# Three batches woven in straight code, the transposed adjacency loaded, and row sums from TensorE

### What is the reference?

```python
# layer 0, per batch; H = 1024
agg = epsilon * x + adj @ x
h   = silu(rmsnorm(agg @ W1 + b1, rms_weight))
x   = layernorm(x + h @ W2 + b2)
# layer 1: adj_hat = adj + I; d = sum(adj_hat, -1) ** -0.5
x   = layernorm(x + relu(((d[:, None] * adj_hat * d[None, :]) @ x) @ W.T + b))
# layer 2
x   = layernorm(x + relu(x @ weight[:D] + (adj @ x) @ weight[D:] + bias))
# layer 3: dinv = where(sum(adj, -1) != 0, 1 / sum(adj, -1), 0), then a scan over the 512 nodes
...
```

### Which lines change?

- The host gives the adjacency already transposed, [batch, 128, 4, 512], and it is loaded straight into adjT; the untransposed one is not loaded by graph_layers, and the 16 transpositions and 4 evacuations per batch are gone.
- The row sums come from 16 TensorE products per batch, each with a 128x128 tile of adjT as weights and a column of ones; ScalarE copies the four columns of sums to rs_all.
- The hardware loops are replaced by straight code over 34 steps. In step i TensorE does layer 0 of batch i, layers 1 and 2 of batch i - 1 and the last feature transposition of batch i - 2.
- The hidden tiles alternate between the PSUM banks HP and G. The relu and its residual are one VectorE instruction for four tiles, and layer 0 makes both its outputs from the unnormalized sum.

Lines left out are marked "...". The helpers of TensorE (aggregate, hidden, out0, out1, out2, features) do the same products as before with waits of their own.

```diff
-        adj_in = [sb(f"adj_in{s}", [P, NT, N]) for s in range(2)]
-        x_in = [sb(f"x_in{s}", [P, NT, D]) for s in range(2)]
-        adjT = [sb(f"adjT{s}", [P, NT, N]) for s in range(2)]
-        dsave = [sb(f"dsave{s}", [P, NT, P]) for s in range(2)]
-        xa = [sb(f"xa{s}", [P, NT, D]) for s in range(2)]
-        xs = [sb(f"xs{s}", [P, NT, D]) for s in range(2)]
-        agg = [sb(f"agg{s}", [P, DC, N]) for s in range(2)]
-        xT = [sb(f"xT{s}", [P, DC, N]) for s in range(2)]
-        x3Tb = [sb(f"x3Tb{s}", [P, DC, N]) for s in range(2)]
+        x_in = [sb(f"x_in{k}", [P, NT, D]) for k in range(2)]
+        adjT = [sb(f"adjT{k}", [P, NT, N]) for k in range(2)]
+        dsave = [sb(f"dsave{k}", [P, NT, P]) for k in range(2)]
+        xa = [sb(f"xa{k}", [P, NT, D]) for k in range(3)]
+        xs = sb("xs", [P, NT, D])
+        agg = [sb(f"agg{k}", [P, DC, N]) for k in range(2)]
+        xT = sb("xT", [P, DC, N])
+        x3Tb = [sb(f"x3Tb{k}", [P, DC, N]) for k in range(2)]
...
+            for i in range(NB + 2):
+                first, later, last = stages(i)
+                if last:
+                    store(i - 2)
+                if i + 2 < NB:
+                    sp.wait_ge(g_full[0], 2 * i + 2)
+                    sp.wait_ge(res_done, i + 1)
+                    load_x(i + 2)
+                if later and i + 1 < NB:
+                    sp.wait_ge(g_full[2], 2 * (i - 1) + 2)
+                    load_adjT(i + 1)
...
+            def degrees(b):
+
+                pe.wait_ge(ld_adjT[b % 2], 16 * (b // 2 + 1))
+                from_step(t_evac, t_at["d", b])
+                for t in range(NT):
+                    for m in range(NT):
+                        last = nc.tensor.matmul(T[0][:, t:t + 1], adjT[b % 2][:, m, t * P:t * P + P], ones[:],
+                                                start=(m == 0), stop=(m == NT - 1))
+                last.then_inc(t_full, 2)
...
+            degrees(0)
+            for i in range(NB + 2):
+                first, later, last = stages(i)
+                if first:
+                    aggregate0(i)
+                if last:
+                    pe.wait_ge(x_done[2], i - 1)
+                    features(("x3", i - 2), xa[(i - 2) % 3])
+                if later:
+                    aggregate1(i - 1)
+                if first:
+                    hidden(i, 0)
+                if later:
+                    out1(i - 1)
+                if first:
+                    hidden(i, 1)
+                    hidden_transposes(i, 0)
+                    hidden(i, 2)
+                    out0(i, 0)
+                    hidden_transposes(i, 1)
+                if later:
+                    pe.wait_ge(x_done[1], i)
+                    features(("x2", i - 1), xa[(i - 1) % 3])
+                    aggregate2(i - 1)
+                if first:
+                    hidden_transposes(i, 2)
+                    out0(i, 1)
+                    hidden(i, 3)
+                if later:
+                    out2(i - 1)
+                if i + 1 < NB:
+                    degrees(i + 1)
+                if first:
+                    hidden_transposes(i, 3)
+                    out0(i, 2)
+                    out0(i, 3)
+                if i == NB:
+                    pe.wait_ge(rs_done, NB)
+                    pe.wait_ge(t_evac, t_at["rs"])
+                    nc.tensor.transpose(T[0][0:NT * NB, 0:P], rs_all[:].rearrange("p t b -> p (t b)"),
+                                        ident[:]).then_inc(t_full, 2)
...
+            def degrees(b):
+
+                act.wait_ge(t_full, t_at["d", b] + 2)
+                nc.scalar.activation(rs_all[:, :, b], T[0][:, 0:NT], ACT.Copy).then_inc(rs_done, 1)
+                act.wait_ge(rs_done, b + 1)
+                act.sem_inc(t_evac, 2)
...
+                if first:
+                    evac_g(0, i, agg[0])
+                if last:
+                    if i - 2 >= 2:
+                        act.wait_ge(out_T[i % 2], 64 * ((i - 2) // 2))
                     for c in range(DC):
...
+                        evac_t(("x3", i - 2), c, x3Tb[i % 2][:, c, :])
+                if later:
+                    evac_g(1, i - 1, agg[1])
+                if first:
+                    square(i, 0)
+                    silu(i, 0)
+                    square(i, 1)
+                    square(i, 2)
+                    silu(i, 1)
+                if later:
                     for c in range(DC):
...
+                        evac_t(("x2", i - 1), c, xT[:, c, :])
+                    evac_g(2, i - 1, agg[1])
+                if first:
+                    silu(i, 2)
+                    square(i, 3)
+                if i + 1 < NB:
+                    degrees(i + 1)
+                if first:
+                    silu(i, 3)
...
+            def norm(layer, b):
+                pool.wait_ge(mv_done[layer], b + 1)
+                step(nc.gpsimd.tensor_scalar(ve[layer][:], mv[layer][:, :, 1], LN_EPS, None, ALU.add))
+                ins = nc.gpsimd.tensor_tensor(rstd[layer][:], ve[layer][:], mhalf[:], ALU.pow)
+                if layer == 0:
+                    step(ins)
+                    ins = nc.gpsimd.tensor_tensor(sc[:], rstd[0][:], dg[:, b % 2, :], ALU.mult)
+                ins.then_inc(rstd_done[layer], 1)
+
+            def degree(b):
+                step(nc.gpsimd.tensor_scalar(rs1[:], rs_all[:, :, b], 1.0, None, ALU.add))
+                step(nc.gpsimd.tensor_tensor(dg[:, b % 2, :], rs1[:], mhalf[:], ALU.pow))
...
+            diag_eps(0)
+            for i in range(NB + 1):
+                first, later, _ = stages(i)
+                if later:
+                    norm(0, i - 1)
+                if first:
+                    diag_one(i)
+                    degree(i)
+                if later:
+                    diag_plain(i - 1)
+                if first:
+                    rms(i, 0)
+                    rms(i, 1)
+                if later:
+                    norm(1, i - 1)
+                if first:
+                    rms(i, 2)
+                    rms(i, 3)
+                if i + 1 < NB:
+                    diag_eps(i + 1)
+                if later:
+                    norm(2, i - 1)
...
-                def row_sums(s):
-                    dve.wait_ge(ld_adj[s], 16 * it + 16)
...
-                    nc.vector.reduce_sum(rs[:, s, :], adj_in[s][:], AX_X).then_inc(rs_done, 1)
-                    dve.wait_ge(rs_done, it * 2 + s + 1)
-                    step(nc.vector.tensor_copy(rs_all[:, :, 2 * it + s], rs[:, s, :]))
...
+            def add_relu(layer, b):
+                dve.wait_ge(o_evac[layer], 4 * b + 4)
+                step(nc.vector.scalar_tensor_tensor(out=xa[b % 3][:], in0=tmp[:], scalar=0.0, in1=xa[b % 3][:],
+                                                    op0=ALU.max, op1=ALU.add))
+
+            def normalize(layer, b):
+                dve.wait_ge(rstd_done[layer], b + 1)
+                if layer == 0:
+                    for t in range(NT):
+                        ins = nc.vector.tensor_scalar(xs[:, t, :], xa[b % 3][:, t, :], mv[0][:, t, 0:1], sc[:, t:t + 1],
+                                                      ALU.subtract, ALU.mult)
+                        if t == NT - 1:
+                            ins.then_inc(xs_done, 1)
+                for t in range(NT):
+                    ins = nc.vector.tensor_scalar(xa[b % 3][:, t, :], xa[b % 3][:, t, :], mv[layer][:, t, 0:1],
+                                                  rstd[layer][:, t:t + 1], ALU.subtract, ALU.mult)
+                    if t == NT - 1:
+                        ins.then_inc(x_done[layer], 1)
...
+                c = i - 1
+                if later:
+                    add_out0(c, 3)
+                if last:
+                    normalize(2, i - 2)
+                if later:
+                    normalize(0, c)
+                if first:
+                    residual0(i)
+                    hidden(i, 0)
+                if later:
+                    for t in range(NT):
+                        take_out(1, c, t)
+                if first:
+                    rms_scale(i, 0)
+                if later:
+                    add_relu(1, c)
+                if first:
+                    hidden(i, 1)
+                if later:
                     settle()
...
+                    statistics(1, c, range(NT))
+                if first:
+                    hidden(i, 2)
+                    rms_scale(i, 1)
+                if later:
+                    normalize(1, c)
+                if first:
+                    rms_scale(i, 2)
+                    add_out0(i, 0)
+                    add_out0(i, 1)
+                    hidden(i, 3)
+                if later:
+                    take_out(2, c, 0)
+                    take_out(2, c, 1)
+                if first:
+                    rms_scale(i, 3)
+                if later:
+                    take_out(2, c, 2)
+                    take_out(2, c, 3)
```

(293 more changed lines are left out.)

385 lines of the change are left out of this document (35 added, 350 removed).

### What does the profiler show before the change?

The page is one execution under the profiler, slowest core; times in us unless marked ns, Lnnn a source line. Parts: engine busy times, 40 slices in busy tenths (PEclk is TensorE's granted clock), DMA queues, the critical chain, the costliest instruction groups (busy, mean ns, idle before and its releaser), DMA issues. The chain is left out here.

```text
span 4693.3 us, 117480 instructions
## 1 busy us (share of the span) xinstructions
PE 4176.4 (89%) x45025; PEld 3052.9 (65%) x45025; DVE 2336.4 (50%) x8878; ACT 1635.7 (35%) x4667; POOL 1493.6 (32%) x3044
## 2 busy tenths in 40 slices
PE   7989999899889998899875989899898989989896
PEld 4556565556556555556554777777777777777775
DVE  3444444544444444444441555555555555555555
ACT  2221222222222222122211554454545445454555
POOL 1111111111111111111111555545454554545455
PEclk9999999999999999999997999999999999999998
DMA  2111111101110111111116121121203012120211
GB/s 84 30 40 36 36 31 31 45 27 31 31 45 31 40 31 31 37 35 31 31 33 212 31 77 33 40 76 40 75 25 91 25 60 56 41 75 25 85 30 25
DMA packets 270842, 222.18 MB, mean 47 GB/s; under 512 B 170256, under 2 KB 230352, under 8 KB 269392
## 3 DMA queue, kind: packets, MB, share of 16 engines
q1 hardware_dynamic: 248400, 182.69, 13.3%
q0 software_dynamic: 5120, 16.78, 1.5%
q10 hardware_dynamic: 16896, 16.78, 1.1%
HBM read 165.58 MB, written 50.63 MB: 46 GB/s over the span
## 5 line engine op out<-in xcount | busy, mean ns | idle before, releaser
L239 PE MATMUL O<-w,hT 128*128 128x256 f32 x2048 | 466.1, 381 | 25.9 <-ACT hT L333 25.9
L239 PEld LDWEIGHTS O<-w,hT 128*128 128x128 f32 x2048 | 386.5, 190 | 125.6 <-issue 77.3
L222 PE MATMUL HP<-w,agg 128*128 128x512 f32 x1024 | 456.9, 594 | 12.1 <-ACT agg L338 12.1
L519 DVE TENSOR_TENSOR hb<-HP,b1r 128x512 f32<-128x512 f32 x256 | 176.8, 691 | 450.8 <-PE HP L222 450.8
L812 PE MATMUL A<-xz,wh_iou 128*64 128x64 f32 x4096 | 291.5, 234 | 100.5 <-DVE xz L1222 74.6
L338 ACT ACTIVATE agg<-G 128x512 f32<-128x512 f32 x192 | 114.7, 597 | 743.2 <-PE G L203 743.2
L812 PEld LDWEIGHTS A<-xz,wh_iou 128*64 128x64 f32 x4096 | 205.4, 136 | 239.3 <-DVE xz L1222 190.3
L1014 ACT ACTIVATE A<-A,bias 128x32 f32<-128x32 f32 x512 | 134.0, 262 | 631.5 <-PE A L812 631.5
L452 POOL TENSOR_SCALAR ve<-mv 128x4 f32<-128x4 f32 x96 | 21.9, 228 | 1017.8 <-DVE mv L553 1017.8
L222 PEld LDWEIGHTS HP<-w,agg 128*128 128x128 f32 x1024 | 187.0, 190 | 224.3 <-issue 222.8
L812 PE MATMUL Z<-xz,wh_iou 128*64 128x64 f32 x8192 | 326.6, 222 | 0.0
(11 more groups left out here) (137 smaller groups left out, 9010.2 us busy)
## 6 DMA issues: line engine op xcount, KB each, us to landing
adj_in<-in_adj SPq DMA_DIRECT2D x32, 1024.0 KB, 5.5
pairs<-pairs_dv SPq DMA_DIRECT2D x64, 448.0 KB
x_in<-in_x SPq DMA_DIRECT2D x32, 512.0 KB, 6.4
x<-xa SPq DMA_DIRECT2D x32, 512.0 KB, 3.0
state<-x ACTq DMA_DIRECT2D x32, 512.0 KB, 10.1
newrows<-in_adj_cols SPq DMA_DIRECT2D x32, 512.0 KB, 3.9
sel<-in_adj_cols SPq DMA_DIRECT2D x32, 512.0 KB, 3.7
out<-newrows POOLq DMA_DIRECT2D x64, 256.0 KB, 4.1
```

Of the source, the lines that this page charges most:

```text
L222: last = nc.tensor.matmul(HP[q][:], agg[s][:, c, t * P:t * P + P], w1[:, c, q * 512:q * 512 + 512], start=(c == 0), stop=(c == DC - 1))
L239: last = nc.tensor.matmul(O[t % 2][:, 0:D], lhsT, rhs, start=(k == 0), stop=(k == len(pairs) - 1))
L519: nc.vector.tensor_tensor(hb[t % 2][:, q * 512:q * 512 + 512], HP[q][:], b1r[:, q * 512:q * 512 + 512], ALU.add).then_inc(h_evac, 1)
```

### How long did it take before?

| | |
|---|---|
| median of 3 runs | 4694.37 us (4693.1 to 4695.51) |
| the profiled execution | 4695.09 us, span 4693.3 us |
| granted TensorE clock, mean of the span | 0.969 |
| busy over the span | PE 4176.4 us (89%), DVE 2336.4 (50%), ACT 1635.7 (35%), POOL 1493.6 (32%) |
| graph layers on TensorE | from 20.05 us to about 2450 us |
| PE busy in 1000 to 1153 us | 140.03 us of 153 us, granted clock 0.96 |
| first work of the scan on TensorE | 2496.55 us |

### Faster or slower?

The kernel now needs 3.5% less time.

The changed kernel takes 4526.23 us, median of 4 runs (4519.99 to 4537.72); the kernel before took 4693.74 us on the same occasions. The ratio is 0.9646, with a 95% interval of 0.9626 to 0.9666: 167.5 us less.

A forecast was written before the change was run, and what follows sets the result against it. TensorE was taken to bound the graph layers: 77 + 31 x 72 + 52 - 2 ends them at about 2359 us instead of 2449, 90 us less, with the scan unchanged. Forecast 4603 us, range 4565 to 4648.

The forecast's parts named there:

- the first step: Start of the graph layers, without overlap: aggregation from about 22 us, end at about 77 us.
- the drain: Layers 1 and 2 of the last batch alone, with four VectorE chains exposed: about 52 us.
- the count of columns: TensorE's work per batch at 1.68 ns a column: 40,960 columns, 68.7 us, plus 2,048 in adjacency transpositions, 3.4 us.
- the 3.9 us: Remainder of a 76.0 us batch in the kernel before: waits and the half-clock work of TensorE after them.
- the 72.0 us of the forecast: Length of one steady step of the changed kernel's graph layers, about 72.0 us.
- The 52 ns a record: Busy time of the scan's 64-column records, used to estimate the row sums' 32 records at about 1.7 us.
- That TensorE bounds the layers: In the graph layers TensorE is the limit; VectorE, about half busy, isn't near one.
- no VectorE chain reaches it in the steady steps: With layer 0 of another batch behind each long VectorE chain, no such chain reaches TensorE in steady steps.
- The waits that stay: TensorE's remaining waits in a step: about 1 us behind the row sums and some 0.5 us of small waits.
- The wait behind the row sums' copy: The next transposition on TensorE waits until ScalarE has copied the row sums: about 1 us.

### Why the direction was right and the size wrong

**The main cause of the 167.5 us is TensorE's waits, covered by another batch.** A kernel that is woven like the changed one but has 16 transpositions per batch in the place of the row sums, so TensorE's work as before (it leaves the row sums out of the computation), needed 66.6 us a batch where the kernel before needed 76.0. The 9.4 us are 5.7 us of idle time (6.5 to 0.74) and 3.6 us of busy time (69.5 to 65.9), the same work at a granted clock of 1.00 for 0.96. The row sums on TensorE then gave 3.0 us of it back, which leaves 6.4 us a batch or 205 us in 32; the first step and the drain, where nothing is woven, gave back some 37 us of them. With the weave alone undone the changed kernel took 5123.22 us instead of 4526.23. Written out as straight code alone, the kernel before gained 25.8 us, so about 0.8 of the 9.4 us a batch belong to that.

The change also took work off VectorE and ScalarE. The old order with that work alone removed was not run, so its share isn't measured; the traces leave it little room. In the kernel before, the two long waits (4.44 and 3.83 us a pair) end a chain of VectorE in which no row sum stands: those run later, from 1082.30 us. The wait for ScalarE's copies of the transposed adjacency is 0.25 us a pair. And the lighter VectorE of the changed kernel still keeps TensorE waiting 6.86 and 7.02 us in the drain, where no other batch covers it.

**The step that failed is the count of columns: it priced a transposition like a product.** The prediction counted 40,960 columns a batch at 1.68 ns, 68.7 us, with each of the 48 transpositions of 128 columns at 0.21 us. A float32 product leaves two records and a transposition one. In the kernel before, eight products of 256 columns stand as "x16" and take 3.45 us from start to start:

```profile
1017.32 3.62 PE L239 MATMUL O<-w,hT 128*128 128x256 f32 x16
1020.77 1.89 PE L239 MATMUL O<-wg,agg 128*128 128x256 f32 x8
```

Eight transpositions stand as "x8" and take 0.87 us. At 0.108 us each the same count gives 63.6 us; the kernel with transpositions in the place of the row sums shows 64.1 (65.9 less 1.7). So waits and low clock had cost 10.2 us of a batch before (76.0 less 64.1 and 1.7) and not 3.9, and that was what the weave could bring back. The record counts stood in the timeline before the change and weren't used. Its busy time contradicts the 3.9 us too: 140.03 of 153 us are 6.5 us of idle time a batch, before any slow work.

**The row sums on TensorE cost; they didn't save.** The prediction took 3.4 us a batch off for the transpositions and put 1.7 us on for the row sums. It is the other way round: 16 transpositions are 16 records of 0.108 us, 1.7 us, and the 16 products are 32 records of about 0.11 us, 3.5 us. In the kernel before, though, the adjacency of one batch in two was transposed behind the wait of 3.83 us, and in the pair read here it took 3.57 us, twice the 1.7:

```profile
1083.67 3.77 PE L193 MATMUL T<-ident,adj_in 128*128 128x128 f32 x16
1087.24 7.34 PE L203 MATMUL G<-adjT,x_in 128*128 128x512 f32 x16
```

On top comes the clock. In two steps of three the granted clock of the stretch from the row sums to the next batch is 0.87. In one of the two the last 32 records take 8.60 us instead of 6.91; in the other they take 7.55, and the eight transpositions ahead of them are 0.83 us slower. Over the 30 steps that is 1.1 us a step: 68.8 us busy, and 67.7 when the same products were taken against 128 equal columns of ones, which kept the clock at 1.00. Against the 72.0 us of the forecast (68.7 of products and transpositions, 1.7 of row sums, 1.5 of waits), a step so measured 64.1 us, 3.6 of row sums (67.7 less 64.1), 1.1 of clock and 0.74 idle: 69.6 us.

**The row sums were mis-sized as well.** The 52 ns a record came from the scan, whose weight tiles are 64 columns wide; the adjacency's are 128 wide. The Trainium skill, TensorE: Matmul & The Clock Gate, section LDWEIGHTS, puts a weight load at the number of its columns over 1.2 in ns, whatever the rows: an estimate of 53 ns for 64 columns and 107 ns for 128. By that rule the weights set the pace of a one-column product, and the trace agrees: 3.63 us for 32 records of one column is 0.113 us each, and with 128 columns of ones they took 3.73 us.

**What held.** That TensorE bounds the layers, and that no VectorE chain reaches it in the steady steps. The waits that stay were forecast too high: 1.5 us a step, and 0.74 were measured. The wait behind the row sums' copy was forecast at 1 us and is 0.40. The first step was forecast to end at 77 us and ended at 79.67; the drain was forecast at 50 us (52 less 2) and took 48 up to the last transposition (2231.2 to 2279.3). The miss is the step. The layers ended 80 us before the forecast (2279 for 2359): 30 steps of 69.6 us instead of 72.0 make 73 us of it, and the last step, which has no row sums to take, was 64.3 us and makes 8. That the total missed by only 77 us is partly luck: the transpositions were priced 4.6 us a step too high and the waits 0.8, while the row sums were 1.9 us too low and the clock behind them, 1.1 us, was missing.

The Trainium skill, Perfetto Trace Analysis, section Transposes, asks for the transpose operation instead of a standard matmul, as it skips the arithmetic. The traces here agree on the time: 0.108 us for the transposition of a float32 tile of 128 columns against 0.216 us for a product of 128 columns (half of 3.45 us over eight products of 256).

### What carries over to other kernels?

When TensorE bounds a stretch but shows a clock below 1.00 and a few long waits per round, as here (0.96, and waits of 4.44 and 3.83 us a pair), weave another batch behind each chain: the waits come back twice, as idle time and as the slow work behind them (5.7 and 3.6 us a batch here). Price TensorE work from rows of its own kind, from start to start, and count records: a transposition is one, a float32 product two, and tiles of 64 weight columns say nothing of tiles of 128. A product with one column cost nearly as much as one with 128 (3.63 and 3.73 us for 16 of them), so summing with ones isn't cheap on TensorE. VectorE was half idle; whether the sums would have cost less there was not run.

### What wasn't expected of the hardware

The clock fell without a long idle gap. In the changed kernel TensorE is busy all the time but 0.74 us a step, yet the granted clock is 0.87 in two of three stretches of this kind (the row sums to the next batch's aggregation):

```profile
1044.00:1055.84 11.84, 11.44 (x73) 10.56 (x72) 4.71 (x13) 1.26 (x3) 3.15 (x4) 1.00 0.00 0
1112.35:1125.88 13.53, 13.12 (x74) 11.74 (x72) 4.71 (x13) 1.26 (x3) 3.15 (x4) 0.87 0.00 0
1182.39:1195.70 13.31, 12.91 (x73) 11.83 (x72) 4.71 (x13) 1.37 (x3) 3.15 (x4) 0.87 0.01 1
```

What the engine did before it fell to the 1.2 GHz level was 3.6 us of one-column products and a wait of 0.41 us. With 128 columns in their place the drop was gone, though the wait was not, and the kernel took 4489.17 us, 37 us less; with 16 transpositions in their place it was gone too. In the first four steps the stretch was slow each time (0.77 in the first three), and from then on every third is spared; why is open.

Straight code instead of hardware loops brought 25.8 us in a kernel whose trace shows no idle time released by a loop. Of a pair's 1.8 us, 0.4 is in shorter waits, and 1.4 is busy time of the same work. In the looped kernel one pair in two took 152.8 us and the other 151.0, with the same waits but 1.9 us more busy time; written out, the pairs took 150.2.
